# A graph layer in two passes: edge rows go through W1 and are scatter-added into stored layer-1 rows

**Profile.** How to read it: one execution, slowest core, us unless ns; L and a number is a source line. 1 busy time by engine, 2 the same in 40 slices (tenths; PEclk the granted TensorE clock), 3 DMA queues, 4 the chain that set the end, 5 groups by cost and what they waited for, 6 DMA issues and landing times.

```text
span 1290.2 us, 25862 instructions
## 1 busy us (share of the span) xinstructions
PE 1273.7 (99%) x7688; PEld 1123.7 (87%) x7688; DVE 1169.2 (91%) x2566; ACT 978.2 (76%) x1700; POOL 510.6 (40%) x525
## 2 busy tenths in 40 slices
PE   9999999999999999999999999999999999999995
PEld 8888888888888888888888888888898888888885
DVE  7999888888888999999999999999987888888886
ACT  6878787888878788887888888887867565656563
POOL 0000000000000555655656556565522666767765
PEclk9999999999999999999999999999999999999998
DMA  8776777668654668687687776866625344434431
GB/s 296 248 277 229 250 272 255 245 232 291 239 201 147 201 200 259 195 230 226 197 259 200 223 230 194 259 204 181 203 91 159 105 138 125 141 125 138 138 108 68
DMA packets 94184, 257.42 MB, mean 200 GB/s; under 512 B 16816, under 2 KB 30760, under 8 KB 81756
## 3 DMA queue, kind: packets, MB, share of 16 engines
q1 hardware_dynamic: 63696, 207.96, 45.9%
q0 software_dynamic: 30432, 48.77, 16.9%
HBM read 117.11 MB, written 142.04 MB: 201 GB/s over the span
## 4 chain that ended last, share of the span: by engine, by line
PE 98%; DVE 1%; issue 0%; POOL 0%; ACT 0%; POOLq 0%; ACTq 0%; DVEq 0%
PE z L975 58%; PE z L1032 27%; PE xT L934 10%; PE xT L1046 3%; PE z L928 0%; DVE y L890 0%; POOL out_dram L582 0%; DVE stats L895 0%; POOLq L166 0%; DVE mean_var L904 0%; ACT h_hi L606 0%; ACT std L636 0%; ACT z L610 0%; ACT y L663 0%; ACTq L166 0%
## 5 line engine op out<-in xcount | busy, mean ns | idle before, releaser
L606 ACT ACTIVATE h_hi<-z,bias 128x512 fp32r<-128x512 f32 (+1 forms) x492 | 339.5, 690 | 189.8 <-PE z L975 182.2
L610 ACT ACTIVATE z<-z,bias 128x512 f32<-128x512 f32 (+1 forms) x492 | 324.1, 659 | 0.0
L693 DVE TENSOR_TENSOR h_lo<-z,h_hi 128x1024 fp32r<-128x1024 f32 (+1 forms) x246 | 297.2, 1208 | 1.3 <-ACT z L610 1.2
L536 POOL DMA_INDIRECT aggr_table<-sums,add_at x98 | 167.4, 1708 | 108.9 <-DMA aggr_table<-sums,add_at 67.0
L1032 PE MATMUL z<-hi_w,h_hi 128*128 128x256 f32 (+1 forms) x980 | 198.7, 283 | 2.1 <-DVE y L890 2.1
L685 DVE TENSOR_TENSOR x_lo<-xT,x_hi 128x1024 fp32r<-128x1024 f32 (+2 forms) x121 | 147.2, 1216 | 59.1 <-ACT x_hi L597 57.6
L1032 PE MATMUL z<-hi_w,h_lo 128*128 128x256 f32 (+1 forms) x980 | 196.6, 281 | 0.0
L1032 PE MATMUL z<-lo_w,h_hi 128*128 128x256 f32 (+1 forms) x980 | 196.5, 282 | 0.0
L663 ACT ACTIVATE y<-y,minus_mean,rstd 128x256 f32<-128x256 f32 (+1 forms) x344 | 183.2, 596 | 4.4 <-DVE minus_mean L839 4.3
L895 DVE BATCH_NORM_STATS2 stats<-y 128x6 f32<-128x256 f32 (+1 forms) x490 | 172.2, 414 | 6.0
L1032 PEld LDWEIGHTS z<-hi_w,h_hi 128*128 128x128 f32 (+1 forms) x980 | 159.0, 189 | 12.2 <-issue 2.2
(11 more groups left out here) (93 smaller groups left out, 2065.0 us busy)
## 6 DMA issues: line engine op xcount, KB each, us to landing
aggr_table<-zeros SPq DMA_DIRECT2D x40, 1280.0 KB, 9.9
out_dram<-y SPq DMA_DIRECT2D x48, 1024.0 KB, 4.0
xin<-in_x_dram SPq DMA_DIRECT2D x47, 1024.0 KB
dst_add<-in_dst_dram SPq DMA_DIRECT2D x48, 256.0 KB, 4.3
e_in<-in_edge_attr_dram SPq DMA_DIRECT2D x24, 512.0 KB, 5.1
x_edge<-xg SPq DMA_DIRECT2D x24, 512.0 KB
xin<-x_edge SPq DMA_DIRECT2D x24, 512.0 KB, 4.9
xg<-in_x_dram,x_from POOLq DMA_INDIRECT x98
```

The source lines that it names most:

```text
L536: nc.gpsimd.indirect_dma_start(out=table[:, :], in_=sums[0:P, pair.slot(2), j, :], in_offset=None, out_offset=bass.IndirectOffsetOnAxis(ap ...
L606: nc.scalar.activation(hi[:, step.slot(2), m, 0:N], z[:, m, 0:N], ACT.Relu, bias=bias[:, m:m + 1]).then_inc(high_done, 1)
L610: nc.scalar.activation(z[:, m, 0:N], z[:, m, 0:N], ACT.Relu, bias=bias[:, m:m + 1]).then_inc(relu_done, 1)
L693: nc.vector.tensor_tensor(lo[:, step.slot(2), :, 0:N], kept[:, :, 0:N], hi[:, step.slot(2), :, 0:N].bitcast(FP32), ALU.subtract).then_inc( ...
```

**Old kernel.**

| | before |
|---|---|
| time, median of 3 (range) | 1292.22 us (1292.04 to 1292.36) |
| profiled execution: its time, span of the trace | 1292.05 us, 1290.2 us |
| PE busy | 1273.7 us, 99% of the span |
| DVE busy | 1169.2 us, 91% |
| ACT busy | 978.2 us, 76% |
| POOL busy | 510.6 us, 40% |
| granted TensorE clock, mean | 0.997 |
| DMA moved | 257.42 MB, 200 GB/s |

**Reference program.**

```python
aggr = jax.ops.segment_sum(edge_features, receivers_idx, num_segments=num_vertex)
collected = jnp.concatenate([vertex_features, aggr], axis=-1)
h = jax.nn.relu(collected @ W1 + b1)
h = jax.nn.relu(h @ W2 + b2)
x = _layernorm(x + h @ W3 + b3, axis=-1)
```

**Modification.** The kernel runs two passes. In the first, x goes through its half of W1 with the rows of the result on the partitions, and these layer-1 rows (without the ReLU) are stored in HBM: tiles 0 to 63, with b1 added, into a table, the other 34 into a second tensor, for whose rows the table is filled with b1. Between the tiles, from the 62nd on, the merged edge groups go through the other half of W1, and the products, 512 rows of a group at a time, are scatter-added into the table. The adds of a group wait for all adds of the groups before it. In the second pass, which loads the table once all adds have landed, each node tile is loaded (for tiles from 64 on, GpSimd adds the second tensor), transposed, and goes through ReLU, layers 2 and 3, the residual, for which x is loaded again, and the norm. The edge steps, the list of x rows, the gathers and the scatter over the output are gone. The ReLU of layer 1 is on the operand copy after the transpose; the four norm rows of a step are all ScalarE's (of a node step before, three); adding b3 to x is GpSimd's instead of VectorE's.

```diff
+    KEPT = 64
+    FIRST_GROUP = KEPT - 2
...
+    CLEAR0 = KEPT * STEP
...
+    units = [("tile", c) for c in range(FIRST_GROUP)] + [("group", 0)]
+    units += [("tile", c) for c in range(FIRST_GROUP, KEPT)]
+    rest = KEPT
+    for n in range(1, GROUPS + 1):
+        units.append(("group", n))
+        for _ in range(2 if n % 4 == 1 else 1):
+            units.append(("tile", rest))
+            rest += 1
+    units += [("tile", c) for c in range(rest, TILES)]
+    U1 = len(units)
...
+            def phase1(u):
+                if u.c < A_LOOP[1] and u.c % 2 == 1:
+                    sp.dma_start(table[bass.ds(u.turns(2, CLEAR, CLEAR0), CLEAR), :].rearrange(
+                        "(p j) d -> p (j d)", j=CLEAR_SUB),
+                        bias1[:, :, :].rearrange("p j d -> p (j d)")).then_inc(cleared, 16)
+                ahead = tile_at(u + 1)
+                if ahead and ahead.c % 2 == 1:
...
+                if done and done.c % 2 == 1:
+                    rows_out(sp, u - 1)
+                    if done.c < KEPT:
+                        store_pair(table, zout, kept, done, 0)
+                    else:
+                        store_pair(z_rest, zout, kept, done, CLEAR0)
+                if u.c == A_LOOP[1]:
...
+
+            sp.wait_ge(added, 16 * CHUNKS)
+            load_pair(zin, z_loaded, table, Step(0, 0), 0)
+            load_pair(zin, z_loaded, table, Step(0, 2), 0)
+            sp.wait_ge(transposed, U1 + 2)
+            load_pair(zin, z_loaded, table, Step(0, 4), 0)
...
+            pool.wait_ge(cleared, 16 * CLEARS)
+            for n in range(2):
+                pool.wait_ge(kept[n], all_kept(n, KEPT // 2))
+            for n in range(GROUPS + 1):
+                P, J = group_shape(n)
+                pool.wait_ge(own_known, n + 1)
+                pool.wait_ge(sums_copied, n + 1)
+                reached(pool, added, 16 * subs_ahead(n))
                 apart()
...
+                for j in range(J):
+                    chunk = group_id(n) * SUB + j
+                    nc.gpsimd.indirect_dma_start(
+                        out=table[:, :], in_=sums[0:P, n % 2, j, :], in_offset=None,
+                        out_offset=bass.IndirectOffsetOnAxis(ap=own_i[0:P, chunk:chunk + 1], axis=0),
+                        compute_op=ALU.add).then_inc(added, 16)
+
+            pool.wait_ge(bias3_loaded, 16)
+
+            def phase2(s):
+                rest = s + 3
+                if exists(rest) and rest.c >= KEPT:
+
+                    P, half, t = lanes(rest.c), rest.c // 2 % 2, rest.c % 2
+                    reached(pool, z_loaded[half], rest.turns(4, 16, 16 * parts_of(rest.c)))
+                    reached(pool, rest_loaded[half],
+                            rest.turns(4, 16, 16 * parts_of(rest.c) - KEPT // 4 * 16))
                     apart()
...
+            def phase1(u):
+                done = u - 1
+                tile, group = tile_at(done), group_at(done)
+                if group is not None:
+                    P, J = group_shape(group)
+                    reached(act, rows_done, done.count(plus=1))
+                    reached(act, added, 16 * subs_ahead(group - 1) if group > 1 else 0)
+                    nc.scalar.copy(sums[0:P, group % 2, 0:J, :], acc[done.slot(2)][0:P, 0:J, :]
+                                   ).then_inc(sums_copied, 1)
+                elif tile and tile.c >= KEPT:
+                    P, half = lanes(tile.c), tile.c // 2 % 2
+                    reached(act, rows_done, done.count(plus=1))
+                    reached(act, kept[half], tile.turns(4, 16))
+                    nc.scalar.copy(zout[0:P, half, tile.c % 2, :, :], acc[done.slot(2)][0:P, :, :]
+                                   ).then_inc(rest_copied, 1)
+                if u.c + 1 < U1:
...
+            def phase1(u):
+                done = u - 1
+                tile = tile_at(done)
+                if tile and tile.c < KEPT:
+                    half = tile.c // 2 % 2
+                    if tile.c == 0:
+                        dve.wait_ge(bias1_loaded, 16)
+                    reached(dve, rows_done, done.count(plus=1))
+                    reached(dve, kept[half], tile.turns(4, 16))
+                    nc.vector.tensor_tensor(
+                        zout[:, half, tile.c % 2, :, :], acc[done.slot(2)][:, :, :],
+                        bias1[:, 0:1, :].to_broadcast([LANES, SUB, D]), ALU.add).then_inc(rows_kept, 1)
+                if u.c + 1 < U1:
+                    low_of(u + 1, *shape_at(u + 1), False)
+                if u.c in (1, 2, 3):
...
+            def merge(v, n):
+
+                P, J = group_shape(n)
+                pe.wait_ge(e_split, n + 1)
+                pe.wait_ge(same_done, subs_ahead(n + 1))
+                reached(pe, split, v.count(plus=-1))
+                for k in range(KD):
+                    passes = [(e[0:P, n % 2, j, k * LANES:(k + 1) * LANES], j)
+                              for j in reversed(range(J)) for e in (e_hi, e_lo)]
+                    for at, (e, j) in enumerate(passes):
+                        blocks = blocks_of(j)
+                        last = nc.tensor.matmul(
+                            vT[v.slot(2)][:, k, 0:blocks * P].rearrange("p (b q) -> p b q", b=blocks),
+                            e, same[0:P, n % 2, SAME[j]:SAME[j] + blocks, 0:P],
+                            start=at == 0, stop=at == len(passes) - 1)
+                last.then_inc(transposed, 1)
+
...
+            def rows_times(to, P, J, hi, lo, name):
+
+                for j in range(J):
+                    cols = slice(j * P, (j + 1) * P)
+                    passes = [(v[:, k, cols], w[name][:, k, :])
+                              for v, w in ((hi, w_hi), (hi, w_lo), (lo, w_hi)) for k in range(KD)]
+                    for n, (v, w) in enumerate(passes):
+                        last = nc.tensor.matmul(to[0:P, j, :], v, w, start=n == 0,
                                                 stop=n == len(passes) - 1)
...
+            def phase1(u):
+                if u.c + 1 < U1:
+                    operand_of(u + 1)
+                if u.c < U1:
+                    group = group_at(u)
+                    if u.c == 0:
+                        pe.wait_ge(weights_split, 1)
+                    if u.c == FIRST_GROUP:
+                        pe.wait_ge(weights_split, len(raw))
+                    reached(pe, split, u.count(plus=1))
+                    if u.c >= 2:
+                        rows_out(pe, u - 2)
+                    rows_times(acc[u.slot(2)], *shape_at(u), v_hi[:, u.slot(2)], v_lo[:, u.slot(2)],
+                               "w1x" if group is None else "w1a").then_inc(rows_done, 1)
 
...
+            def rows_of_z1(step):
+                half = step.c // 2 % 2
+                reached(pe, z_loaded[half], step.turns(4, 16, 16 * parts_of(step.c)))
+                if step.c >= KEPT:
+                    reached(pe, z_summed, step.count(plus=1 - KEPT))
+                transpose(step + U1, lanes(step.c), zin[:, half, step.c % 2, :, :])
...
+            def phase2(s):
+                if s.c == 0:
+                    rows_out(pe, Step(0, U1 - 2))
+                    rows_out(pe, Step(0, U1 - 1))
                 if exists(s):
...
+                    v, N = s + U1, lanes(s.c) * SUB
+                    reached(pe, split, v.count(plus=1))
+                    reached(pe, h2_split, s.count())
+                    for m in range(KD):
+                        passes = [(w["w2"][:, k, m * LANES:(m + 1) * LANES], h[:, v.slot(2), k, 0:N])
+                                  for w, h in ((w_hi, v_hi), (w_lo, v_hi), (w_hi, v_lo))
+                                  for k in range(KD)]
+                        for n, (w, h) in enumerate(passes):
+                            last = nc.tensor.matmul(z2[:, m, 0:N], w, h, start=n == 0,
+                                                    stop=n == len(passes) - 1)
+                        last.then_inc(z2_done, 1)
+                if exists(s + 2):
+                    rows_of_z1(s + 2)
                 if exists(s - 1):
                     step = s - 1
...
                     reached(pe, h2_split, step.count(plus=1))
                     reached(pe, y_summed, step.count())
...
```

More of the change, by code:

```diff
@@ L120, in parts_of @@
         return len(lane_parts(lanes(c)))
[L122 to L144, removed]
@@ L146, in run_slots, with tile_at, group_at, group_id @@
-    def run_slots(engine, slot):
+    def tile_at(u):
+        if u.c < FIRST_GROUP:
+            return u if u.c >= 0 else None
+        if u.c < U1 and units[u.c][0] == "tile":
+            return Step(0, units[u.c][1])
+        return None
+    def group_at(u):
+        if FIRST_GROUP <= u.c < U1 and units[u.c][0] == "group":
+            return units[u.c][1]
+        return None
+    def group_id(n):
+        return n - 1 if n else GROUPS
+    def group_shape(n):
+        return (LANES, SUB) if n else (edge_lanes, TAIL_SUB)
```

(218 more changed lines are left out.)

832 lines of the change are left out of this document (243 added, 589 removed).

**Estimate beforehand.** TensorE, 98% of the chain, was taken to bound the kernel before; its sum falls by 138 us to about 1154, plus 15 (table fill), 42 (scatter-adds) and 10 (turn) gives 1221 us, range 1165 to 1285.

**Outcome.** The edit saved 1.1% of the run time.

| | before | after |
|---|---|---|
| time, median (range) | 1292.29 us (1292.04 to 1292.5) | 1278.47 us (1272.42 to 1281.76) |
| ratio to before, 95% interval | | 0.9888 (0.985 to 0.9925) |
| profiled execution: time, span | 1292.05 us, 1290.2 us | 1272.42 us, 1270.6 us |
| PE, DVE busy | 99%, 91% | 93%, 76% |
| granted TensorE clock, mean | 0.997 | 0.978 |

The kernel is 14 us, 1.1%, faster; 71 us had been forecast. The page of the kernel after: the span, three rows of the 40 slices, and the chain by engine and by line.

The account below looks back on a forecast made before the run.

Parts of the forecast that it names:

- 15 for the fill of the table: First pass: a tile has 3.7 us of TensorE but moves 1.38 MB, 3.9 us at 354 GB/s; with queueing, 15 us added.
- 42 for the scatter-adds: Edge groups: a group's serial adds take 12.4 us, 298 us for 24 groups against TensorE's 256 us of work: 42 us.
- 10 for the turn: Between the two passes: the turn drains the pipeline, 10 us.
- its 1154 us: TensorE's sum after the change: edge steps and half-group merges removed, transposes and group work added, down 138 us to about 1154.
- ScalarE might run a little behind: Second pass: ScalarE has up to 6.5 us a tile, equal to TensorE's 6.5; left to the range.
- its way to a slower kernel: Second pass at 7.2 us a tile as ScalarE and GpSimd's adds fall behind, adds landing in 8 us: 1335 us; slower 0.10.
- the forecast's prices: TensorE: 0.23 us a 512-column matmul, 0.118 us a 256-column one, 0.87 us for a tile's transposes; 5.4 us a group.
- The estimate: DMA while the table is filled: a share of 0.74 moved 262 GB/s, so all engines would move 354, 3.9 us a tile.

**Why the forecast of 1221 us missed.**

What was right: TensorE's work falls. By the pitches of the trace after, a first-pass tile takes it 3.74 us (3.7 forecast), a group 5.5 (5.4), a second-pass tile 6.50 (6.5): 98 tiles, 24 groups and the short one come to 1138 us. That is 126 us below the 1264 us (98% of 1290.2) that TensorE held of the kernel before. This is why the kernel is faster at all.

The main cause of the small gain: waits eat nearly all of that. Of the 1270.6 us of the profiled execution, 133 go to waits and a slowed clock, where the kernel before lost about 26. By the pitches above they are 19 us up to 270 us (the start, the short edge group and the first whole one), 56 us from there to 576 us, where edge groups and tiles alternate, 17 us at the turn between the passes, 26 us in the second pass, where GpSimd's adds hold up VectorE, and 15 us at the end. The forecast had 88 us for all this: 15 for the fill of the table, 42 for the scatter-adds, 10 for the turn, and 21 that its 1154 us held beyond TensorE's work. The step that failed is the second pass, in which it put nothing into the sum for GpSimd's adds; they cost 22 us by experiment. Next comes the stretch of the edge groups, 14 us more than forecast. These two were tried by experiments, the rest is read from the trace.

1. The edge groups: the forecast had put 42 us into the sum because the scatter-adds of a group run in series, 12.4 us a group. That price was right (12.3 measured), but the stretch lost 56 us (306 us for about 250 us of work), and the adds are only half of the cause. Two limits lie on top of each other: the four scatter-adds of a group, and VectorE's order, by which e_lo, the low half of the edge rows that TensorE's merge reads, is ready about 1.74 us after TensorE is, in every one of 24 groups. With half the scatter-adds the kernel took 1275.4 us (1278.5 with all); with e_lo moved ahead of the next tile's low half and all the scatter-adds 1300.3, for the adds then took 13.7 us a group; with both edits 1226.8. Either limit alone keeps the stretch as long or longer; only without both does it fall, by 49 us from the first of these. With half the scatter-adds half of the edge rows are missing from the output, so 1226.8 us shows a limit and is not a kernel to be had.

2. The second pass: here the forecast failed. It priced a tile at TensorE's 6.5 us, left to its range that ScalarE might run a little behind, and named GpSimd's adds, "which no row prices", only in its way to a slower kernel, as falling behind themselves; the sum held nothing for them. ScalarE was busy 512 of 626 us there, and none of TensorE's larger waits names it. GpSimd was busy 288 of 626 us and did not fall behind either: its adds hold up VectorE. The adds take 2.41 us each, and VectorE's minus_mean, 0.16 us long, takes a median of 0.87 us because it ends with the add under way (so in all 59 of 98 cases that met one; the other 39 took at most 0.165 us); the residual sum behind it is late and TensorE waits. Leaving the adds out took 22 us off (1256.2 us after 1278.5), and the tiles then went at 6.50 us from end to end of the pass; with the adds kept and the pass written out without its loops the kernel took 1282.0. The Trainium skill, page "SBUF — State Buffer", section "Who interferes with whom", says that a VectorE instruction with two SBUF inputs contends with a GpSimd instruction that reads SBUF, and calls the ports that they share an exclusive lock. The trace agrees: minus_mean has two SBUF inputs and ends 0.015 to 0.040 us after the add, and the reciprocal just before it, with one input, keeps its 0.18 us beside the adds.

3. The turn between the passes was put at 10 us and cost 17: the last scatter-adds land 10.5 us after their issue, the first rows come 5.4 us later, and TensorE, idle for 11.6 us, goes on at half speed for part of the time (the granted clock from 576 to 604 us is 0.76 on average). At about 599 us a pair of 512-column matmuls starts 0.85 us after the one before instead of 0.47: the lower of the clock's levels of 1.2 and 2.4 GHz. This is read from the trace and was not tried.

4. The 15 us for the filling of the table did not come: from 20 to 230 us, at 365 GB/s with all DMA engines busy, a tile still took TensorE's 3.74 us, the first few tiles apart.

5. The median of the timed runs lies 6 us above the profiled execution. Their clocks go from 0.972 to 0.978, with the highest in the fastest run. In the profiled execution much of the slow clock stands in the stretch of the groups: after some of the 1.74 us waits a 256-column matmul starts 0.21 us after the one before instead of 0.12. That the clock makes the whole 6 us is not shown.

Of the 57 us between 1221 and 1278, the adds of the second pass are the largest piece (22 by the run, 26 by the trace). The stretch of the groups adds 14, start and end together 13 (34 measured, 21 in the sum), the turn 7, TensorE's own work 5 (1138 us, 1133 by the forecast's prices), the median 6, and the difference between time and span 2; the 15 us for the fill that did not come go off. These pieces are rounded, and the start and the end are differences of the trace that were not tried.

**What to carry to other kernels.**

Price work that moves to an idle engine by what it does to the engines beside it: GpSimd had time for the adds (38% busy), and they still cost 22 us through a VectorE operation of four words a partition. When the chain of waits and an engine's own waits name different causes for the same stretch, expect two limits on top of each other, and test them together as well as one by one: here half the scatter-adds alone gained 3 us, the new order of VectorE alone lost 22, and the two together gained 52.

**What was not expected of the hardware.**

- A VectorE instruction of four words a partition took up to 2.32 us beside GpSimd's adds, and 0.16 us in all 98 cases with the adds left out. Whenever it met an add, it ended just behind it (59 of 59, by 15 to 40 ns).
- From 20 to 230 us the DMA engines moved 365 GB/s at a share of 1.00. The estimate, from 262 GB/s at a share of 0.74 in the kernel before, was 354. The Trainium skill, page "SBUF — State Buffer", section "A bandwidth-pool intuition that's wrong (but worth ruling out)", has in its table of paths about 358 GB/s between HBM and a core; here the measurement is slightly above it.
- Scatter-adds became slower when only VectorE's order beside them had changed: 13.7 us for a group of four after 12.3, for the same bytes. Why is open.
